# The small tiles of the variance are allocated behind the output tiles of an adaptive layer norm and feed-forward kernel

## The chip, the core and the metric

The kernel runs on one core of one Trainium2 chip. The metric is the time of one execution on the device, in microseconds (us). Several executions were timed, and one more was recorded by the profiler; both are given below. Differences of about 0.2% are the least that can be told from no change.

## What is computed

`x` is 128 batches of 128 channels by 1024 positions, in float32. Each batch goes through a projection whose weights and bias are chosen by a subject number, then through a layer norm over the 1024 positions, then through a product with the signs of a 1024 by 1024 weight matrix. The result is scaled, shifted and added to `x`.

```python
w = weights[subjects]                       # (128, 128, 128)
h = jnp.einsum('bct,bcd->bdt', x, w) + bias[subjects][:, :, None]
mean = jnp.mean(h, axis=-1, keepdims=True)
var = jnp.mean(jnp.square(h - mean), axis=-1, keepdims=True)
hn = (h - mean) * jax.lax.rsqrt(var + EPS) * ln_weight + ln_bias
out = jnp.einsum('bsk,ok->bso', hn, jnp.sign(weight))
x = x + out * jnp.max(jnp.abs(weight)) * gamma + beta
```

(In the kernel the 1024 positions of one batch stand along the free axis of `x`, and after the projection the 128 rows of `h_ps` stand for positions within a block of 128. The kernel's mapping of axes is the same before and after.)

## The kernel before

Each batch is one window of a software pipeline that is written out by hand: every engine has its own program, and semaphores with names such as `hi_done` and `big_read` join them. Most of the 128 windows run in loops whose bodies hold four windows.

For one batch:

- ScalarE (ACT) sums `xs` (L207), makes the negative mean (L210), and writes the centred batch to `xc` (L215). It later makes `hw` from `h` in eight pieces (L230), rounds it to `hi` (L222), and squares `h` into `sq` (L238).
- TensorE (PE) projects: eight matmuls with blocks of `xc` as the stationary operand and `subj_w` as the moving one, into `h_ps` (L278). Then comes one matmul of 64 columns with `fold` as the stationary and `sq_split` as the moving operand, into `var_ps` (L288). Then comes the large product (L308): 32 matmuls of 512 columns, with eight blocks of `hi` and eight of `lo` as stationary operands, each used for two halves of `signT`. `signT` is the moving operand and stays in SBUF for the whole kernel.
- VectorE (DVE) takes `h` out of PSUM (L387), makes `lo` (L403), sums the squares in chunks into `sq_turn` (L409) and splits the sums into `sq_split` (L414, L416), makes `var_own` and `var_eps` (L425), scales the large product into `scaled` (L367), adds `xs` into `ys` (L376), and shifts `xs` (L395).
- GpSimd (POOL) makes `rstd` from `var_eps` and `neg_half` (L572).
- SyncE (SP) issues the loads of `xs` and the stores of `ys`.

All SBUF tiles are allocated by `sb(...)` in the order in which the program names them, one behind the other, and stay where they are. `hi`, `lo`, `hw`, `h` and `xc` have two buffers of 4096 bytes per partition each. A block of 128 columns is 512 bytes, so the stationary operands of a product start 512 bytes apart. The moving operand of one matmul is 2048 bytes.

The last product, `last_large_product`, issues the same matmuls in another order: the half of `signT` is the outer loop there, so each matmul has another block of `signT` than the one before it.

Of the kernel before, what the change touches and what calls it, by code (L numbers as in the profile page):

```python
# [36 lines left out]
B, C, T = 128, 128, 1024  # L37
S = 8
P = 128
K = T // P  # L40
HALF = 512
Q = 32
# [4 lines left out]
def adaln_ffn(nc, x, subject, bias, cond_w, weight, gamma, beta, ln_w, ln_b, out):  # L47
    f32, f32r, bf16 = mybir.dt.float32, mybir.dt.float32r, mybir.dt.bfloat16
# [3 lines left out]
    with ctx:  # L52
        def sb(name, shape, dt=f32):
            return ctx.enter_context(nc.sbuf_tensor(name, shape, dt))
# [13 lines left out]
        lnw_t = sb("lnw_t", [P, K])  # L68
        lnb_t = sb("lnb_t", [P, K])
        subj_id = sb("subj_id", [1, B], mybir.dt.int32)  # L70
        fold = sb("fold", [P, P], f32r)
        fold_row = sb("fold_row", [P, Q])
        own_mean = sb("own_mean", [P, 2 * T // Q])
        own_row = sb("own_row", [P, P // Q])
        ident = sb("ident", [P, P], bf16)
        w_max = sb("w_max", [P, K])
        w_max_row = sb("w_max_row", [P, 1])
# [12 lines left out]
        hi = sb("hi", [P, 2, T], f32r)  # L90
        lo = sb("lo", [P, 2, T], f32r)
        sq = sb("sq", [P, T])
        sq_turn = sb("sq_turn", [P, T // Q])
        sq_split = sb("sq_split", [P, 2, 2, T // Q], f32r)
        var_own = sb("var_own", [P, 2 * T // Q])
        var_eps = sb("var_eps", [P, 2])
        rstd = sb("rstd", [P, 2])
        neg_half = sb("neg_half", [P, 1])
        scaled = sb("scaled", [P, T])
        ys = sb("ys", [P, 2, T])  # L100


        big_ps = ps("big_ps", [P, 2, T])
# [498 lines left out]
```

## Time and profile before

| | |
|---|---|
| median of 3 runs | 1232.96 us (1231.73 to 1233.41) |
| profiled execution | 1234.21 us |
| its span, first to last instruction | 1232.2 us |
| mean granted TensorE clock | 0.999 |
| busy share: PE, DVE, ACT, POOL | 99%, 81%, 73%, 15% |

A row of the timeline gives the start in us from the span's start, the duration of the merged group, the engine, the line, and the tiles (output, arrow, inputs). PEld is the load of a stationary operand into TensorE. The recorded duration of a matmul is longer than its distance to the next one, because matmuls are pipelined; the distance between starts tells what one costs.

### The profile page before, as it was taken

To read this page: it belongs to the slowest core of one execution; us is meant where nothing else is said; L and a number is where in the kernel's file an instruction comes from. 1 tells how busy PE (TensorE), PEld (TensorE's weight loads), DVE (VectorE), ACT (ScalarE), POOL (GpSimd) and SP (SyncE) were. 2 spreads that over 40 slices of the span, in tenths; PEclk is the share of its full clock that TensorE was granted. 3 is DMA by queue.
4 is the path that set the end of the run, shared out by engine and by line. 5 is a ranking of instruction groups with operands and counts; after the bars stand their busy time and mean duration, and the time that the engine had idled before them with its cause. 6 is when DMAs were issued, how large, how long until landed. Compare 5 with 4: busy or idle time off the path is not lost.

```text
span 1232.2 us, 20908 instructions
## 1 busy us (share of the span) xinstructions
PE 1214.8 (99%) x6368; PEld 1029.8 (84%) x6369; DVE 1000.3 (81%) x1311; ACT 902.0 (73%) x1802; POOL 186.5 (15%) x136
## 2 busy tenths in 40 slices
PE   6999999999999999999999999999999999999998
PEld 5788888888888888888888888888888888888886
DVE  7888788888878878888887887888888788788886
ACT  6677777777777777777777777777777777777773
POOL 0111111111111111111111111111111111111111
PEclk9999999999999999999999999999999999999999
DMA  7122332332332233233233233333323333332331
GB/s 273 69 103 103 124 114 102 117 122 102 104 133 103 102 125 113 102 117 121 102 105 133 102 102 126 112 102 117 121 102 106 132 102 102 125 113 102 118 121 68
DMA packets 41723, 140.65 MB, mean 114 GB/s; under 512 B 6385, under 2 KB 7410, under 8 KB 41714
## 3 DMA queue, kind: packets, MB, share of 16 engines
q1 hardware_dynamic: 39632, 140.53, 32.6%
q10 hardware_dynamic: 2082, 0.01, 0.1%
q8 instruction: 5, 0.08, 0.0%
q14 instruction: 4, 0.03, 0.0%
HBM read 73.41 MB, written 67.11 MB: 114 GB/s over the span
## 4 chain that ended last, share of the span: by engine, by line
PE 96%; DVE 2%; issue 1%; DMA 1%; ACT 1%; POOL 0%; SPq 0%; DVEq 0%
PE big_ps L308 77%; PE h_ps L278 18%; DMA w_rows<-in_L_ffn_weight 1%; DVE signT L433 0%; PE var_ps L288 0%; DVE h L387 0%; DVE lo L403 0%; DVE sq_turn L409 0%; DVE xs L395 0%; ACT hw L230 0%; ACT hi L222 0%; ACT w_sign L243 0%; DVE scaled L498 0%; DVE ys L376 0%; PE big_ps L330 0%
## 5 line engine op out<-in xcount | busy, mean ns | idle before, releaser
L308 PE MATMUL big_ps<-signT,hi 128*128 128x512 f32 x2064 | 661.1, 401 | 2.0 <-DVE signT L433 2.0
L308 PE MATMUL big_ps<-signT,lo 128*128 128x512 f32 x2064 | 648.7, 395 | 0.0
L308 PEld LDWEIGHTS big_ps<-signT,lo 128*128 128x128 f32 x2064 | 389.6, 189 | 91.8
L308 PEld LDWEIGHTS big_ps<-signT,hi 128*128 128x128 f32 x2064 | 380.2, 189 | 81.8 <-DVE signT L433 2.3
L230 ACT ACTIVATE hw<-h,lnw_t 128x128 f32<-128x128 f32 x1024 | 314.0, 389 | 133.3 <-DVE h L387 133.3
L572 POOL TENSOR_TENSOR rstd<-var_eps,neg_half 128x1 f32<-128x1 f32 x128 | 185.4, 1449 | 1003.0 <-DVE var_own L425 995.4
L403 DVE TENSOR_TENSOR lo<-hw,hi 128x1024 fp32r<-128x1024 f32 x129 | 158.1, 1226 | 151.0 <-ACT hi L222 151.0
L278 PEld LDWEIGHTS h_ps<-subj_w,xc 128*128 128x128 f32 x2048 | 249.7, 192 | 10.6
L207 ACT ACTIVATE x_copy<-xs 128x1024 f32<-128x1024 f32 x128 | 135.4, 1058 | 162.9 <-DMA xs<-in_x 162.9
L278 PE MATMUL h_ps<-subj_w,xc 128*128 x2048 | 250.4, 276 | 0.0
L387 DVE TENSOR_TENSOR h<-h_ps,bias_dev 128x1024 f32<-128x1024 f32 x128 | 156.8, 1225 | 46.2 <-PE h_ps L278 45.7
L367 DVE SCALAR_TENSOR_TENSOR scaled<-big_ps,rstd,out_gain 128x1024 f32<-128x1024 f32 x127 | 162.5, 1280 | 13.0 <-issue 10.7
L409 DVE TRANSPOSE_TENSOR_REDUCE sq_turn<-sq 128x32 f32<-128x1024 f32 x128 | 158.4, 1238 | 0.0
L395 DVE TENSOR_TENSOR xs<-xs,out_shift 128x1024 f32<-128x1024 f32 x128 | 156.0, 1220 | 0.0
L376 DVE TENSOR_TENSOR ys<-scaled,xs 128x1024 f32<-128x1024 f32 x127 | 154.4, 1216 | 0.0
L215 ACT ACTIVATE xc<-xs,x_mean_neg 128x1024 f32<-128x1024 f32 x128 | 147.4, 1151 | 6.5
L222 ACT ACTIVATE hi<-hw 128x1024 fp32r<-128x1024 f32 x129 | 136.9, 1061 | 4.1
L238 ACT ACTIVATE sq<-h 128x1024 f32<-128x1024 f32 x128 | 133.9, 1046 | 0.0
L288 PE MATMUL var_ps<-sq_split,fold 128*128 128x64 f32 x128 | 35.4, 276 | 2.3 <-DVE sq_split L416 2.3
L210 ACT ACTIVATE x_mean_neg<-x_sum 128x1 f32<-128x1 f32 x128 | 26.0, 203 | 4.0
L416 DVE TENSOR_TENSOR sq_split<-sq_turn,sq_split 128x32 fp32r<-128x32 f32 x128 | 24.5, 192 | 4.4
L425 DVE SCALAR_TENSOR_TENSOR var_own<-var_ps,own_mean 128x64 f32<-128x64 f32 x128 | 27.9, 218 | 0.0
(33 smaller groups left out, 136.2 us busy)
## 6 DMA issues: line engine op xcount, KB each, us to landing
xs<-in_x SPq DMA_DIRECT2D x128, 512.0 KB, 4.0
out<-ys SPq DMA_DIRECT2D x127, 512.0 KB, 2.9
w_rows<-in_L_ffn_weight SPq DMA_DIRECT2D x8, 512.0 KB, 7.9
subj_w<-in_L_cond_weights SPq DMA_DIRECT2D x1, 512.0 KB, 12.7
bias_dev<-in_fside_8xS SPq DMA_DIRECT2D x1, 512.0 KB, 13.3
out_gain<-in_L_ffn_gamma SPq DMA_DIRECT2D x1, 512.0 KB, 8.7
out_shift<-in_L_ffn_beta SPq DMA_DIRECT2D x1, 512.0 KB, 9.5
out<-ys SPq DMA_DIRECT2D x2, 256.0 KB, 2.0
```

Source lines behind the costliest of these rows:

```text
L215: nc.scalar.activation(xc[:, par, :], xs[:, u % UNROLL, :], ACT.Identity, bias=x_mean_neg[:, par:par + 1]).then_inc(centred, 1)
L222: nc.scalar.activation(hi[:, par, :], hw[:, par, :], ACT.Copy).then_inc(hi_done, 1)
L230: last = nc.scalar.activation(hw[:, par, k * P:(k + 1) * P], h[:, par, k * P:(k + 1) * P], ACT.Copy, scale=lnw_t[:, k:k + 1])
L278: last = nc.tensor.matmul(h_ps[:, k * P:(k + 1) * P], xc[:, par, k * P:(k + 1) * P], subj_w[:, bass.ds(s, 1), :].rearrange("c a d -> c (a ...
L308: return nc.tensor.matmul(big_ps[:, par, o:o + HALF], part[:, par, k * P:(k + 1) * P], signT[:, k, o:o + HALF], start=(k == 0 and part is hi),
L367: nc.vector.scalar_tensor_tensor(scaled[:], big_ps[:, par, :], rstd[:, par:par + 1], out_gain[:], ALU.mult, ALU.mult).then_inc(big_read, 1)
L376: nc.vector.tensor_tensor(ys[:, u % 2, :], scaled[:], xs[:, u % UNROLL, :], ALU.add)\
L387: nc.vector.tensor_tensor(h[:, par, :].rearrange("p (k d) -> p k d", k=K), h_ps[:].rearrange("p (k d) -> p k d", k=K), bias_dev[:, bass.ds ...
L395: nc.vector.tensor_tensor(xs[:, u % UNROLL, :], xs[:, u % UNROLL, :], out_shift[:], ALU.add).then_inc(shifted, 1)
L403: nc.vector.tensor_tensor(lo[:, par, :], hw[:, par, :], hi[:, par, :].bitcast(f32), ALU.subtract).then_inc(lo_done, 1)
L409: nc.vector.tensor_reduce(sq_turn[:], sq[:].rearrange("p (n d) -> p n d", d=Q), AX.X, ALU.add, apply_transpose=True).then_inc(sq_turned, 1)
L572: nc.gpsimd.tensor_tensor(rstd[:, par:par + 1], var_eps[:, par:par + 1], neg_half[:], ALU.pow).then_inc(rstd_done, 1)
```

## The change

The tiles `fold`, `fold_row`, `own_mean`, `own_row`, `sq_turn`, `sq_split` and `var_own` are allocated last, behind `ys`. `neg_half` moves forward to the place ahead of `ident`, and `var_eps` and `rstd` stay in front of `scaled`. Nothing else is edited. Every engine has the same instructions in the same order, with the same semaphores, shapes and types; only the SBUF addresses in them differ.

```diff
@@ -68,10 +68,7 @@
         lnw_t = sb("lnw_t", [P, K])
         lnb_t = sb("lnb_t", [P, K])
         subj_id = sb("subj_id", [1, B], mybir.dt.int32)
-        fold = sb("fold", [P, P], f32r)
-        fold_row = sb("fold_row", [P, Q])
-        own_mean = sb("own_mean", [P, 2 * T // Q])
-        own_row = sb("own_row", [P, P // Q])
+        neg_half = sb("neg_half", [P, 1])
         ident = sb("ident", [P, P], bf16)
         w_max = sb("w_max", [P, K])
         w_max_row = sb("w_max_row", [P, 1])
@@ -90,14 +87,17 @@
         hi = sb("hi", [P, 2, T], f32r)
         lo = sb("lo", [P, 2, T], f32r)
         sq = sb("sq", [P, T])
+        var_eps = sb("var_eps", [P, 2])
+        rstd = sb("rstd", [P, 2])
+        scaled = sb("scaled", [P, T])
+        ys = sb("ys", [P, 2, T])
+        fold = sb("fold", [P, P], f32r)
+        fold_row = sb("fold_row", [P, Q])
+        own_mean = sb("own_mean", [P, 2 * T // Q])
+        own_row = sb("own_row", [P, P // Q])
         sq_turn = sb("sq_turn", [P, T // Q])
         sq_split = sb("sq_split", [P, 2, 2, T // Q], f32r)
         var_own = sb("var_own", [P, 2 * T // Q])
-        var_eps = sb("var_eps", [P, 2])
-        rstd = sb("rstd", [P, 2])
-        neg_half = sb("neg_half", [P, 1])
-        scaled = sb("scaled", [P, T])
-        ys = sb("ys", [P, 2, T])
```

The addresses in the two built programs, in bytes from a partition's start:

| tile | before | after | moved by | before mod 512 | after mod 512 |
|---|---|---|---|---|---|
| `signT`, `subj_w`, `bias_dev`, `out_gain`, `out_shift` | 16512 and on | same | 0 | 128 | 128 |
| `xs` | 116672 | 115776 | -896 | 448 | 64 |
| `xc` | 133056 | 132160 | -896 | 448 | 64 |
| `h`, `hw`, `hi`, `lo`, `sq` | `hi` 161792 | `hi` 160896 | -896 | 0 | 128 |
| `fold` | 66240 | 193728 | +127488 | 192 | 192 |
| `sq_split` | 182400 | 194784 | +12384 | 128 | 224 |
| `scaled`, `ys` | `ys` 187360 | `ys` 185536 | -1824 | 480 | 192 |

## Rows read from the trace of the kernel before

**Rows 1.** The page, part 1: busy time, share and instructions of each engine.
```profile
span 1232.2 us, 20908 instructions
PE 1214.8 (99%) x6368; PEld 1029.8 (84%) x6369; DVE 1000.3 (81%) x1311; ACT 902.0 (73%) x1802; POOL 186.5 (15%) x136
```

**Rows 2.** The page, part 4: the chain that ended last, by engine.
```profile
PE 96%; DVE 2%; issue 1%; DMA 1%; ACT 1%; POOL 0%; SPq 0%; DVEq 0%
```

**Rows 3.** Busy time by stretch, three stretches of ten windows; TensorE's clock behind POOL.
```profile
100.00:193.33 93.33, 93.33 (x492) 79.27 (x491) 76.08 (x101) 69.64 (x141) 14.63 (x10) 1.00 0.32 112
600.00:693.33 93.33, 93.33 (x492) 79.26 (x491) 76.05 (x101) 69.68 (x142) 14.63 (x11) 1.00 0.32 112
1000.00:1093.33 93.33, 93.33 (x492) 79.26 (x491) 76.14 (x101) 69.70 (x141) 14.63 (x10) 1.00 0.33 112
```

**Rows 4.** Timeline of TensorE over one window: start us, us, what.
```profile
600.18 0.62 PE L308 MATMUL big_ps<-signT,hi 128*128 128x512 f32 x2
600.64 0.64 PE L308 MATMUL big_ps<-signT,lo 128*128 128x512 f32 x2
601.11 0.62 PE L308 MATMUL big_ps<-signT,hi 128*128 128x512 f32 x2
...
603.43 0.62 PE L308 MATMUL big_ps<-signT,lo 128*128 128x512 f32 x2
603.89 1.95 PE L278 MATMUL h_ps<-subj_w,xc 128*128 x16
605.60 0.28 PE L288 MATMUL var_ps<-sq_split,fold 128*128 128x64 f32 x1
605.71 0.72 PE L308 MATMUL big_ps<-signT,hi 128*128 128x512 f32 x2
606.26 0.62 PE L308 MATMUL big_ps<-signT,lo 128*128 128x512 f32 x2
...
615.04 0.72 PE L308 MATMUL big_ps<-signT,hi 128*128 128x512 f32 x2
```

**Rows 5.** Timeline of the other engines in the same window.
```profile
604.12 0.19 DVE L416 TENSOR_TENSOR sq_split<-sq_turn,sq_split 128x32 fp32r<-128x32 f32 x1
605.25 1.15 ACT L215 ACTIVATE xc<-xs,x_mean_neg 128x1024 f32<-128x1024 f32 x1
...
610.82 1.23 DVE L403 TENSOR_TENSOR lo<-hw,hi 128x1024 fp32r<-128x1024 f32 x1 [1.20 <-ACT hi L222]
```

**Rows 6.** Timeline of TensorE in the last product, whose matmuls stand apart.
```profile
1220.82 0.40 PE L308 MATMUL big_ps<-signT,lo 128*128 128x512 f32 x1
1221.06 0.39 PE L308 MATMUL big_ps<-signT,hi 128*128 128x512 f32 x1
1221.29 0.39 PE L308 MATMUL big_ps<-signT,lo 128*128 128x512 f32 x1
...
1227.79 0.40 PE L308 MATMUL big_ps<-signT,lo 128*128 128x512 f32 x1
```

**Rows 7.** Timeline of TensorE in an early window.
```profile
53.38 0.30 PE L288 MATMUL var_ps<-sq_split,fold 128*128 128x64 f32 x1 [2.03 <-DVE sq_split L416]
...
55.31 1.05 PE L308 MATMUL big_ps<-signT,lo 128*128 128x512 f32 x2
56.16 1.05 PE L308 MATMUL big_ps<-signT,hi 128*128 128x512 f32 x2
57.02 1.05 PE L308 MATMUL big_ps<-signT,lo 128*128 128x512 f32 x2
```

**Rows 8.** Busy time by stretch, the same place; TensorE's clock behind POOL.
```profile
55.30:57.80 2.50, 2.50 (x7) 1.97 (x6) 2.50 (x5) 2.50 (x7) 0.80 (x1) 0.50 0.00 2
```

**Rows 9.** Timeline of the weight loads.
```profile
603.67 1.98 PEld L278 LDWEIGHTS h_ps<-subj_w,xc 128*128 128x128 f32 x16
605.57 0.19 PEld L288 LDWEIGHTS var_ps<-sq_split,fold 128*128 128x128 f32 x1
605.68 0.30 PEld L308 LDWEIGHTS big_ps<-signT,hi 128*128 128x128 f32 x2
606.03 0.42 PEld L308 LDWEIGHTS big_ps<-signT,lo 128*128 128x128 f32 x2
```

**Rows 10.** Groups of instructions by line: busy us, mean ns, idle before and its releaser.
```profile
L395 DVE TENSOR_TENSOR xs<-xs,out_shift 128x1024 f32<-128x1024 f32 x128 | 156.0, 1220 | 0.0
L376 DVE TENSOR_TENSOR ys<-scaled,xs 128x1024 f32<-128x1024 f32 x127 | 154.4, 1216 | 0.0
```

## The prediction

> **What bounds the kernel now.** I read the busy shares first, then the chain of waits, then three stretches of ten windows, and then one window in the timeline. TensorE is busy for 1214.8 of 1232.2 us [rows 1], and 96% of the chain that ended last is its own work [rows 2]. Those two views say where to look, but a share is an average, so the stretches matter more: at 100, 600 and 1000 us TensorE is busy for 93.33 of 93.33 us, at a clock of 1.00, while VectorE has 76 us and ScalarE 70 us of work [rows 3]. The steady part is thus TensorE from end to end, with no gap that another engine could open or close.
>
> One window lasts from the large product's start at 605.71 to the next one's at 615.04, which is 9.33 us [rows 4]. The projection takes 605.60 - 603.89 = 1.71 us of it, the small matmul of the variance 0.11 us, and the 32 matmuls of the large product the remaining 7.51 us. Inside the product, the seven pairs from 600.18 to 603.43 take 3.25 us, so one matmul costs 3.25 / 14 = 0.2321 us. There are 4128 of them, about 958 us or 78% of the span. Only their cost, or that of the projection, can move the total by more than a fraction of a per cent.
>
> How late the others are decides whether a faster TensorE would keep what it gains. `sq_split` is ready at 604.12 + 0.19 = 604.31 [rows 5], and the weight load for its matmul begins at 605.57 [rows 9]: 1.26 us to spare. `lo` is ready at 612.05 for a product that begins at 615.04, 2.99 us to spare. `xc` is ready at 606.40 [rows 5] for a projection at 603.89 + 9.33 = 613.22. All three would have to grow by over a microsecond per window before TensorE waited.
>
> **The change part by part.** Nothing is added, removed or reordered on any engine. What moves is addresses, in four groups.
>
> (1) `hi`, `lo` and `xc`, TensorE's stationary operands, move by -896 bytes. That is 7 x 128, so their place within 128 bytes stays what it was; within 512 bytes `hi` and `lo` go from 0 to 128, where `signT` stands before and after. Does the cost of a matmul depend on that? The trace has a lot of different addresses in it already. The 32 matmuls of a window step through 16 stationary blocks, 512 bytes apart, and 16 moving pieces, 2048 bytes apart, and the two buffers alternate. If the cost hung on a bit of the address at or above 512 for the stationary operand, or 2048 for the moving one, some pairs would be slower than others. The pairs come 0.46 and 0.47 us apart all through [rows 4], which is rounding and 0.01 us of scatter. The last product orders the same matmuls otherwise, with another block of `signT` each time, and takes 1227.79 - 1220.82 = 6.97 us for 30 steps, 0.2323 us each [rows 6]. Same cost, other order. So addresses from 512 bytes up don't matter here, and those below 128 don't change. What is left untested is the stationary operand's place in steps of 128 within 512, against the moving one's.
>
> For that place there is an argument, though no row. The load of 128 float32 columns, 512 bytes, costs 1.71 / 16 = 0.107 us where loads follow each other [rows 4], and the moving operand runs through 2048 bytes in 0.232 us. The weight read therefore covers all 512 bytes of such a period once, and the moving read does four rounds of it meanwhile or after. Wherever the two begin, each meets the other at every distance within the 512 bytes. A meeting that costs something would be shifted in time, not removed. I take 0 for this term. Its bounds from the rows: below, the excess over what the columns alone take. After a wait of 2.03 us for `sq_split` in an early window the granted clock fell to its lower level, 1.2 GHz [rows 7, 8], and there pairs stand 56.16 - 55.31 = 0.85 and 57.02 - 56.16 = 0.86 us apart [rows 7], 0.427 us a matmul, which is 512 columns at 1.2 GHz. At 2.4 GHz that is 0.2133 us, so 0.2323 - 0.2133 = 0.019 us of every matmul is something other than columns, and losing all of it saves 4128 x 0.019 = 78 us. Above, a matmul whose weight load isn't hidden: the first of a product takes (606.26 - 605.71) - 0.232 = 0.318 us, since its load begins at 605.68, just ahead of it [rows 4, 9]. At that price for all, 4128 x 0.086 = 355 us more. The second is far away, as nothing delays a load here; the value nearest to the rows is the 0.2323 us that two orders of addresses share.
>
> That the excess is there at full clock and absent at half clock says that something with a fixed rate, outside the array, supplies the data. It may be the memory. This is why I don't put the chance of an effect at nothing.
>
> For such data the Trainium skill ("TensorE: Matmul & The Clock Gate", Back-to-back issue gap) gives N / 2.4 + 2.5 ns at full clock, 215.8 ns for 512 columns; by it 16.5 ns of the 232.3 measured here are unexplained, and if the addresses caused them and the change cured them, the estimate would be 1233 - 68 = 1165 us. The same page (Step-by-step: what each phase is for) holds that TensorE has two independent SBUF read ports and that loading the next weights doesn't take bandwidth from the running matmul; by that, the result is no change, and no run here shows it yet.
>
> (2) The projection's stationary `xc` goes from 448 to 64 within 512 bytes, so each block crossed such a boundary before and still does. Its 16 loads fill 1.71 us at 0.107 us each [rows 4], which is 128 columns at 1.2 GHz; they leave no room for a gain. I take 0. If they lost one tenth, 0.17 us a window would be 22 us in all.
>
> (3) `fold` keeps its place within 512 bytes. `sq_split` now starts at 32 within 64 bytes where it started at 0, and is read by one matmul of 64 columns per window. That matmul holds TensorE for 605.71 - 605.60 = 0.11 us [rows 4]. Zero below; if it doubled, 128 x 0.11 = 14 us. I take 0, since VectorE's tiles show no such price: before the change `scaled` and `ys` are the tiles at 32 within 64 bytes, and the addition that reads one and writes the other takes 1216 ns, while the one over `xs` and `out_shift`, both at 0, takes 1220 [rows 10].
>
> (4) VectorE, ScalarE, GpSimd and the transfers get other addresses too. Whatever they gain is worth nothing, as they wait for TensorE; a loss is covered by the 1.26 us in front of `sq_split`, up to 1.26 / 7.6 = 17% of VectorE's work per window [rows 3]. Such a loss isn't in sight in rows 10. I take 0.
>
> The sum: 0 + 0 + 0 + 0 on a span of 1232.2 us. The profiled execution took 1234.21 us, 2.0 us around its span, and lies 1.25 us above the median of the runs. So the forecast for the median is 1233.0 us.
>
> **The rivals.**
>
> *A quarter of the excess goes.* If reads of the two operands hinder each other only within the same block of 128 bytes out of 512, then a shift by one such block changes about a quarter of what that costs: 4128 x 0.019 / 4 = 19.6 us, giving 1213. The excess speaks for it, and that half clock has none; the equal cost in two orders doesn't speak against it, as neither order touches this bit. The argument from the full sweep does.
>
> *All of the excess goes.* Then a matmul costs 0.2133 us and the time is 1233 - 78 = 1155. The window would be 8.72 us, and `sq_split` would still be 0.65 us early, so all of it would reach the end. It asks that one block's difference explains everything.
>
> *Slower, by the same meeting.* After the change `hi`, `lo` and `signT` all start at 128 within 512 bytes, and the weight load starts at the same time as the matmul ahead of it (606.03 [rows 9]; two matmuls at 605.71 and 606.26 with one at about 606.03 between them [rows 4]). Both reads would begin at the same place of the period, where they were 128 bytes apart. If that costs a quarter of the excess more, the time is 1253; if each matmul takes the 0.24 us that the longest single steps show (1220.82 to 1221.06 [rows 6]), it is 1233 + 4128 x 0.0077 = 1265. It decides as soon as a matmul takes over 0.6 ns more, which is 2.5 us in all.
>
> *The change doesn't do what it says.* It does: the built addresses differ, and are listed above.
>
> **How the numbers follow.** No change, 1233 within 0.2%: 0.61, which is the likeliest, as two orders of operands cost the same. A quarter gone, 1213 to 1230: 0.11. All or most gone, 1155 to 1213: 0.08. Slower by up to a quarter, 1236 to 1253: 0.13, `sq_split`'s 14 us within it. Slower beyond that: 0.07. Faster by over 0.2% is 0.19, slower 0.20. About 0.2%, 2.5 us, is the least that a measurement of this kernel can tell from no change. The range 1213 to 1253 holds 0.61 + 0.11 + 0.13 = 0.85; leaving out either side's quarter would leave out more than 2 in 10.
>
> **What would show it right or wrong.** In the profile after, pairs of matmuls in the product should stand 0.46 to 0.47 us apart, the window should last 9.33 us, and stretches of 93.33 us should again hold 492 matmuls with TensorE busy throughout. If pairs stand 0.43 us apart, or 0.48, the place within 512 bytes matters, and term (1) was wrong. If the projection no longer takes 1.71 us, or the variance's matmul 0.11 us, it was (2) or (3). If TensorE waits for `sq_split`, then (4) was. Should the time move with all of these unchanged, look at the first 60 us, where TensorE does wait for others.

## The result and the profile after

The changed kernel takes 1214.78 us (median of 4 runs, 1214.16 to 1216.01), against 1232.44 us for the kernel before in the same measurement (1231.73 to 1233.41). The ratio is 0.9858, with a 95% interval of 0.9845 to 0.9871: 1.4% faster, 17.7 us. The forecast was no change.

The page after, its span and part 1 (busy us, share, instructions), which answers to [rows 1]:

```profile
span 1212.3 us, 20908 instructions
PE 1194.9 (99%) x6368; PEld 1025.6 (85%) x6369; DVE 997.3 (82%) x1311; ACT 902.2 (74%) x1802; POOL 186.6 (15%) x136
```

The same number of instructions, and TensorE still busy for 99%. The 20 us came out of TensorE's own work (1214.8 to 1194.9), not out of a wait. Next is the busy time by stretch, the same stretch as the second line of [rows 3], and then three stretches of ten of the new, shorter windows:

```profile
600.00:693.33 93.33, 93.33 (x498) 80.23 (x497) 77.11 (x102) 70.74 (x142) 14.63 (x10) 1.00 0.33 118
...
100.00:191.93 91.93, 91.93 (x491) 79.05 (x491) 75.85 (x101) 69.70 (x140) 14.64 (x10) 1.00 0.32 114
600.00:691.93 91.93, 91.93 (x492) 79.06 (x491) 75.85 (x100) 69.68 (x141) 14.63 (x10) 1.00 0.32 114
1000.00:1091.93 91.93, 91.93 (x491) 79.05 (x491) 75.84 (x101) 69.69 (x140) 14.63 (x10) 1.00 0.32 114
```

A stretch of 93.33 us holds 498 matmuls where it held 492. Ten windows take 91.93 us in place of 93.33, so a window takes 9.193 us in place of 9.333. The timeline of TensorE over one window shows where, beside [rows 4]:

```profile
602.40 1.95 PE L278 MATMUL h_ps<-subj_w,xc 128*128 x16
604.10 0.28 PE L288 MATMUL var_ps<-sq_split,fold 128*128 128x64 f32 x1
604.21 0.71 PE L308 MATMUL big_ps<-signT,hi 128*128 128x512 f32 x2
604.76 0.62 PE L308 MATMUL big_ps<-signT,lo 128*128 128x512 f32 x2
605.22 0.63 PE L308 MATMUL big_ps<-signT,hi 128*128 128x512 f32 x2
605.68 0.62 PE L308 MATMUL big_ps<-signT,lo 128*128 128x512 f32 x2
606.15 0.62 PE L308 MATMUL big_ps<-signT,hi 128*128 128x512 f32 x2
606.60 0.62 PE L308 MATMUL big_ps<-signT,lo 128*128 128x512 f32 x2
607.06 0.61 PE L308 MATMUL big_ps<-signT,hi 128*128 128x512 f32 x2
607.51 0.62 PE L308 MATMUL big_ps<-signT,lo 128*128 128x512 f32 x2
607.96 0.62 PE L308 MATMUL big_ps<-signT,hi 128*128 128x512 f32 x2
...
611.14 0.61 PE L308 MATMUL big_ps<-signT,lo 128*128 128x512 f32 x2
611.59 1.61 PE L278 MATMUL h_ps<-subj_w,xc 128*128 x13
```

The projection takes 604.10 - 602.40 = 1.70 us and the variance's matmul 0.11 us, as before. The large product takes 611.59 - 604.21 = 7.38 us, and took 7.52. It also has a shape of its own now. Until 607.06 the pairs stand 0.45 to 0.47 us apart, much as before. From there to the end, nine pairs from 607.06 to 611.14 take 4.08 us, 0.2267 us a matmul, and every pair is alike. The 0.140 us that a window saves make 17.9 us in 128 windows, close to the measured 17.7.

A row of two matmuls hides what the single ones do. From the starts of single matmuls in the two traces, to the nanosecond, these are the steps from one to the next, behind the first step of a product:

| product | steps, ns |
|---|---|
| before | 232, 228, 230, 232, 241, 233, 231, then the same seven again, to the end |
| before, last product (halves of `signT` in the outer loop) | 240, 232, 228, 230, 232, 241, 233, 231, and so on: the same seven, entered elsewhere |
| after | 233, 236, 224, 231, 236, 228, 232, 231, then 226 or 227 to the end |
| after, last product | 232, 231, then 226 or 227 to the end |

All windows but the first few of a trace show the same series within 2 ns. The addresses can't make a series of seven: `signT`'s half changes with every matmul, or after sixteen in the last product, `hi` and `lo` alternate after two, or one in the last product, and the place within 512 bytes is the same for all 32. So a matmul's own addresses don't settle what it costs: something carries over from one to the next. Before the change these delays go round for ever; after it they die down to a steady, shorter step.

The two profiled spans differ by 19.9 us. Of these, the 2 us over 17.9 are no gain of the change. In the profile of before the clock fell to 1.2 GHz for seven matmuls of an early window [rows 7, 8]. After the change TensorE waited there too, 1.61 us for `sq_split` where it had been 2.03, but kept its clock. First the timeline, then the same place in the view of stretches (TensorE's clock behind POOL, here 1.00):

```profile
52.30 0.30 PE L288 MATMUL var_ps<-sq_split,fold 128*128 128x64 f32 x1 [1.61 <-DVE sq_split L416]
...
55.28 0.62 PE L308 MATMUL big_ps<-signT,hi 128*128 128x512 f32 x2
55.73 0.61 PE L308 MATMUL big_ps<-signT,lo 128*128 128x512 f32 x2
```

```profile
55.30:57.80 2.50, 2.50 (x13) 2.07 (x12) 1.68 (x4) 2.47 (x10) 1.46 (x1) 1.00 0.48 180
```

Among the experiments' profiles some have this dip and some haven't, whatever their layout. The experiment that puts the large tiles back to where they were before has none and a span of 1229.2 us. So it isn't part of what the addresses do.

The other engines stayed early enough. Timeline of VectorE in the window above, beside [rows 5]:

```profile
602.77 0.19 DVE L416 TENSOR_TENSOR sq_split<-sq_turn,sq_split 128x32 fp32r<-128x32 f32 x1
```

`sq_split` is ready at 602.96 for a matmul at 604.10, 1.14 us to spare where it had been 1.29 before its matmul at 605.60.

### The profile page after: what moved, and what is told of

The parts are those of the page before. It is cut to its first block, busy times and chain, and to the rows that moved or that the text cites. A ratio compares the mean times of both kernels' runs of the same rounds, so it can differ in the third digit from the quotient of the medians.

```text
span 1212.3 us, 20908 instructions
## 1 busy us (share of the span) xinstructions
PE 1194.9 (99%) x6368; PEld 1025.6 (85%) x6369; DVE 997.3 (82%) x1311; ACT 902.2 (74%) x1802; POOL 186.6 (15%) x136
## 4 chain that ended last, share of the span: by engine, by line
PE 95%; DVE 2%; ACT 1%; issue 1%; DMA 1%; POOL 0%; SPq 0%; DVEq 0%; ACTq 0%
PE big_ps L308 76%; PE h_ps L278 18%; DMA w_rows<-in_L_ffn_weight 1%; DVE signT L433 0%; DVE h L387 0%; PE var_ps L288 0%; ACT hw L230 0%; DVE lo L403 0%; DVE sq_turn L409 0%; ACT hi L222 0%; DVE xs L395 0%; ACT w_sign L243 0%; DVE scaled L498 0%; DVE ys L376 0%; PE big_ps L330 0%
## 5 line engine op out<-in xcount | busy, mean ns | idle before, releaser
L308 PE MATMUL big_ps<-signT,hi 128*128 128x512 f32 x2064 | 651.8, 396 | 2.1 <-DVE signT L433 2.1
L308 PE MATMUL big_ps<-signT,lo 128*128 128x512 f32 x2064 | 638.9, 390 | 0.0
```

Of the source, the lines that this page charges most:

```text
L308: return nc.tensor.matmul(big_ps[:, par, o:o + HALF], part[:, par, k * P:(k + 1) * P], signT[:, k, o:o + HALF], start=(k == 0 and part is hi),
```

## The experiments

"Distance" is below the start of a block of `hi` or `lo` minus the start of a piece of `signT`, as a remainder of 256 bytes (the first four runs suggest 256, but don't show it). It is 128 before the change and 0 after it. Within 512 bytes it is 384 before and 0 after. Each kernel's large product was measured in its own trace: its median duration from its first matmul to the projection, and the mean of the thirty steps from its second matmul to its thirty-second, over all windows but the first few. The first step is left out: it takes 0.30 to 0.32 us (0.23 us with narrow weights).

### Which tile, and its place or its distance

*Only `hi` and `lo` move by 128 bytes* (with `sq` and what lies behind):

```diff
+        pad_a = sb("pad_a", [P, 32])
         hi = sb("hi", [P, 2, T], f32r)
         lo = sb("lo", [P, 2, T], f32r)
```

> The kernel before with an unused tile of 128 bytes in front of hi, so that hi, lo and what lies behind them stand 128 bytes further and xc, fold and signT stay. Theory 'distance' (the place of hi and lo against signT within 512 bytes sets the cost of a matmul): distance 0 as after the change, matmuls 0.227 us apart, about 1215 us. Theory 'place' (the place of hi and lo alone within 512 bytes): the same, about 1215 us. Theory 'other tiles' (xc, fold, sq_split or the output tiles bring the gain): 0.2323 us apart and 1232 us.

*All large tiles back, the small ones stay behind* (on the changed kernel):

```diff
+        pad_a = sb("pad_a", [P, 224])
         w_rows = sb("w_rows", [P, K, T])
```

> The changed kernel with an unused tile of 896 bytes in front of w_rows, so that w_rows, xs, xc, h, hw, hi, lo and sq stand again at the addresses of before, while the small tiles of the variance stay behind the output tiles. 'Distance' and 'place': the gain is gone, 1232 us, 0.2323 us a matmul. 'Other tiles': 1215 us as long as it is fold, sq_split or var_own that matter.

*Every tile by 128 bytes*:

```diff
+        pad_a = sb("pad_a", [P, 32])
         signT = sb("signT", [P, K, T], f32r)
```

> The kernel before with an unused tile of 128 bytes in front of signT: every tile moves by 128, so hi and lo stand at 128 within 512 as after the change, signT at 256, and the distance between them is that of before. 'Distance': 1232 us, 0.2323 us a matmul. 'Place': 1215 us, 0.227 us a matmul.

*`hi` and `lo` by 256 bytes*: `pad_a` of `[P, 64]` in front of `hi`.

> The kernel before with an unused tile of 256 bytes in front of hi: hi and lo at 256 within 512, 128 bytes past signT's place. If the distance matters in a period of 256 bytes, this is before again: 1232 us and 0.2323 us. If the period is 512, it is a new point, anywhere from 0.2133 us a matmul (1155 us) to 0.24 (1265 us).

Measured: 1215.08 us for the first, ratio 0.9851 with an interval of 0.9835 to 0.9867; 1231.75 us for the second, ratio 0.999 (0.998 to 0.9999); 1234.14 and 1232.82 us for the third and fourth, one time each beside 1233.01 for the kernel before. The stretches from 600 to 693.33 us, in the order of the four runs:

```profile
600.00:693.33 93.33, 93.33 (x498) 80.22 (x497) 77.02 (x102) 70.86 (x142) 14.64 (x10) 1.00 0.34 117
```

```profile
600.00:693.33 93.33, 93.33 (x492) 79.32 (x491) 76.10 (x102) 69.68 (x140) 14.65 (x10) 1.00 0.33 113
```

```profile
600.00:693.33 93.33, 93.33 (x491) 79.20 (x491) 76.02 (x100) 69.60 (x141) 14.59 (x11) 1.00 0.32 112
```

```profile
600.00:693.33 93.33, 93.33 (x492) 79.20 (x491) 75.96 (x101) 69.61 (x141) 14.63 (x10) 1.00 0.32 112
```

Only the first reaches 498 matmuls. So moving `hi` and `lo` by 128 bytes brings all of the gain, and moving the small tiles brings none: with the large tiles back, the gain is gone. (`sq` and what lies behind it moved too in the first run. A run further below moves `lo` and all behind it by the same 128 bytes, with `hi` left where it was, and gains nothing.) The third run holds `hi` and `lo` at their new place within 512 bytes and the time is that of before, as `signT` moved along: 7.53 us a product in 122 of 127 windows. So it is the distance between the two operands, and not the place of either. The fourth has a distance of 128 where before had -128, and behaves alike, down to the seven steps. That fits a period of 256 bytes. It would fit as well a period of 512 bytes in which 128 to either side costs the same. The run that tells them apart, both tiles 256 bytes further than after the change, was not made.

### How the cost goes with the distance

Eight more distances were made with unused bytes in front of `hi` (32, 64, 96, 192), with `lo` alone moved, and for steps below 32 bytes with a slice, here for 16:

```diff
-        hi = sb("hi", [P, 2, T], f32r)
-        lo = sb("lo", [P, 2, T], f32r)
+        hi = sb("hi", [P, 2 * T + 4], f32r)[:, 4:].rearrange("p (a t) -> p a t", a=2)
+        pad_b = sb("pad_b", [P, 56])
+        lo = sb("lo", [P, 2 * T + 4], f32r)[:, 4:].rearrange("p (a t) -> p a t", a=2)
```

(2 in place of 4 for distance 8. For 240, `pad_c` of `[P, 56]` in front of `hi` besides; for 248, that and 6 in place of 4.) A tile starts on a multiple of 32 bytes in these programs, as their addresses show, so `lo` now starts 8192 + 32 + 224 = 8448 bytes behind `hi`. That is a multiple of 256 and not of 512: in these four kernels `hi` and `lo` have one distance within 256 bytes, but two within 512. And 240 and 248 lie 16 and 8 bytes in front of `signT`'s place, as the expectations say, only if the period is 256; within 512 bytes `hi` stands 240 and 248 behind it.

> The kernel before with 64 unused bytes in front of hi. Runs so far: the place of hi and lo against signT counts in a period of 256 bytes; distance 128 gives 1232 us and a repeating series of seven steps between 0.228 and 0.241 us, distance 0 gives 1215 us and a steady 0.2267 us. This one is distance 192. Theory 'halves' (only the 128-byte half counts, since both reads start on the same half or not): a start inside a half behaves as neither, a cost between 0.227 and 0.2323 us, 1215 to 1232 us. Theory 'meeting point' (narrow banks, and what counts is when in the stream the reads meet): any cost, and it may fall below 0.2267 us.

> 192 unused bytes in front of hi: distance 64. 'Halves': like distance 192, between the two known times. 'Meeting point': a cost of its own, unlike that of distance 192.

> 32 unused bytes in front of hi: distance 160. 'Halves': nearer to 1232 us than distance 192 is. 'Meeting point': a cost of its own.

> 96 unused bytes in front of hi: distance 224, that is 32 bytes before signT's place. 'Halves': nearer to 1215 us than distance 192 is. 'Meeting point': a cost of its own, which may lie below 1215 us.

> The kernel before with 128 unused bytes in front of lo alone: hi at distance 128 from signT, lo at distance 0 within 256. If each load pays its own distance: half way, 0.2296 us a matmul, about 1223 us. If the cost hangs on the series of loads as a whole (each matmul begins where the one before left it): some other time between 1213 and 1237 us, and a series of steps unlike both.

> The changed kernel with hi and lo 16 bytes further, so at distance 16. 'Meeting point' with narrow banks: a cost of its own; distance 0 gives 0.2267 us, distance 224 0.2333. If the reads go by lines wider than 16 bytes: as distance 0, 1215 us. It may be below 1215 us.

> The changed kernel with hi and lo at distance 240, 16 bytes in front of signT's place. If the good place at distance 0 is wider than one line of 16 bytes on this side, 0.227 to 0.230 us and 1213 to 1225 us. If distance 0 is a single favourable point, about 0.233 us and 1235 us, as at distances 16 and 224.

> The changed kernel with hi and lo at distance 8. If the memory is read in pieces of 16 bytes, the weight read crosses from piece to piece two columns earlier, and the time lies between 1215 us and the 1236 us of distance 16; if the piece is 8 bytes or less, it is a point of its own.

> The changed kernel with hi and lo at distance 248, 8 bytes in front of signT's place. If the cost changes smoothly between distance 240 and 0: 0.227 to 0.228 us a matmul and 1213 to 1217 us, the same as after the change. If it depends on how the weight read's pieces of 16 bytes fall, as distance 8 did (0.2307 us): 1220 to 1230 us. A better place would be below 1212 us.

| distance | within 512 bytes | large product, us | mean step, us | time, us |
|---|---|---|---|---|
| 0 (the change) | 0 | 7.38 | 0.2279 | 1214.78 |
| 0 (`hi`, `lo` moved alone) | 0 | 7.38 | 0.2280 | 1215.08 |
| 8 | `hi` 8, `lo` 264 | 7.47 | 0.2307 | 1227.08 |
| 16 | `hi` 16, `lo` 272 | 7.56 | 0.2333 | 1235.60 |
| 64 | 64 | 7.55 | 0.2332 | 1235.59 |
| 128 (before) | 384 | 7.52 | 0.2322 | 1232.44 |
| 128 (by 256 bytes) | 128 | 7.53 | 0.2326 | 1232.82 |
| 160 | 416 | 7.55 | 0.2337 | 1236.85 |
| 192 | 448 | 7.43 | 0.2293 | 1221.16 |
| 224 | 480 | 7.55 | 0.2333 | 1235.92 |
| 240 | `hi` 240, `lo` 496 | 7.40 | 0.2278 | 1216.07 |
| 248 | `hi` 248, `lo` 504 | 7.55 | 0.2332 | 1235.42 |
| `hi` 128, `lo` 0 | `hi` 384, `lo` 0 | 7.54 | 0.2331 | 1235.37 |

Except for the two kernels at 0, the kernel before and 248, each time is that of one run; runs of the kernel before lie between 1231.1 and 1235.5 us. What makes the single runs usable is the trace. A product's duration repeats within 0.02 us in nearly every window (at distance 240 it is 7.36, 7.39 or 7.40 us), and it orders the kernels much as the times do. Distance 248 has eleven runs: ratio 1.0022, interval 1.0013 to 1.0031, so slower than before by 0.2%.

Three things follow. The theory of "halves" falls: distances 64, 160 and 224 lie above both ends, not between them. The cost isn't smooth either. In the kernels with one distance within 512 bytes it goes from 0.2337 us at 416 to 0.2293 at 448, 0.2333 at 480 and 0.2279 at 512, which is 0. And 8 bytes more, from 240 to 248, turn one of the best into one of the worst, against both branches of the expectation for 248. Third, the cost of `hi` and `lo` doesn't add up one by one: with one at 128 and the other at 0 the step isn't the mean of the two (0.2301), but 0.2331, above either. This fits a carry-over from one matmul to the next, as the series of seven shows it. In the mixed kernel the steps repeat in eights: 232, 241, 240, 235, 228, 230, 227, 227 ns. Nor is it locking as such that makes a kernel fast: distance 64 settles after one step and 248 after eight, both at 233 ns. In the mixed kernel's timeline the pairs stand 0.46, 0.48, 0.47 and 0.45 us apart, where the changed kernel has equal ones:

```profile
606.01 0.63 PE L309 MATMUL big_ps<-signT,lo 128*128 128x512 f32 x2
606.47 0.64 PE L309 MATMUL big_ps<-signT,hi 128*128 128x512 f32 x2
606.95 0.62 PE L309 MATMUL big_ps<-signT,lo 128*128 128x512 f32 x2
607.42 0.62 PE L309 MATMUL big_ps<-signT,hi 128*128 128x512 f32 x2
607.87 0.62 PE L309 MATMUL big_ps<-signT,lo 128*128 128x512 f32 x2
```

### Whose cost it is

Next the reads themselves were changed. These kernels compute another product, as their expectations say; the number of their instructions is the same.

```diff
-                return nc.tensor.matmul(big_ps[:, par, o:o + HALF], part[:, par, k * P:(k + 1) * P],
-                                        signT[:, k, o:o + HALF], start=(k == 0 and part is hi),
+                return nc.tensor.matmul(big_ps[:, par, o:o + HALF], part[:, par, k * P + 32:k * P + 32 + 1].broadcast_to([P, P]),
+                                        signT[:, k, o + 0:o + 0 + 1].broadcast_to([P, HALF]), start=(k == 0 and part is hi),
```

> The changed kernel, with each matmul of the large product reading one column of signT 512 times and one column of hi or lo 128 times, in place of 512 and 128 columns; so the product that is computed is another one. Neither read moves through SBUF, and the two columns stand 128 bytes apart within 256. Theory 'meeting point' (the weight read and the moving read delay each other where they meet): they never meet, so a matmul takes 0.2133 us or little over, 1155 to 1170 us. Theory 'own cost' (the 19 ns over the columns belong to the moving read or the load by itself, and the distance only adds the few ns between 0.227 and 0.234): 0.224 us or more, 1205 us or more.

The next has `k * P` in place of `k * P + 32`:

> The same as the run before it in this list, but the two columns stand at the same place within 256 bytes (in different tiles). 'Meeting point': the reads are together for the whole load, so it is the slowest of all, well above 0.234 us a matmul. 'Own cost': as the other.

Then each of the two edits alone (`signT` fixed; `hi` and `lo` fixed):

> The changed kernel, with signT read at one column 512 times in each matmul of the large product (another product than the reference's), while hi and lo are read as ever. 'Both together' (the excess over 0.2158 us comes from two reads that step through the same banks): 0.2158 us a matmul, 1176 us. 'The weight read alone': 0.2267 us, 1215 us.

> The changed kernel, with one column of hi or lo read 128 times in each weight load (another product than the reference's), while signT is read as ever. 'Both together': 0.2158 us, 1176 us. 'The moving read alone': 0.2267 us or more, 1215 us or more.

And short weight reads, which also leave out three quarters of what a matmul writes:

```diff
-                return nc.tensor.matmul(big_ps[:, par, o:o + HALF], part[:, par, k * P:(k + 1) * P],
+                return nc.tensor.matmul(big_ps[:32, par, o:o + HALF], part[:, par, k * P:k * P + 32],
```

> The changed kernel, with only the first 32 of 128 columns of each block of hi and lo loaded and multiplied in the large product, so three quarters of its output are left out; signT is read as ever. 'Through the weight reads': the time in which both reads go on is a quarter, so of the excess of 0.011 to 0.018 us some 0.003 to 0.005 us is left: 0.219 to 0.221 us a matmul, 1187 to 1195 us. 'The moving read by itself': 0.226 us or more, 1212 us or more.

| reads | mean step, us | large product, us | time, us |
|---|---|---|---|
| both fixed, 128 bytes apart | 0.2158 | 6.99 | 1175.90 |
| both fixed, same place | 0.2158 | 6.99 | 1176.33 |
| `signT` fixed, weights step | 0.2158 | 6.99 | 1174.78 |
| weights fixed, `signT` steps | 0.2307 | 7.48 | 1225.13 |
| 32 of 128 weight columns, `signT` steps | 0.2314 | 7.41 | 1218.37 |

(With the weights fixed a product takes 7.42, 7.48 or 7.50 us from window to window.) Both expectations for the two fixed reads were missed: 0.2158 us lies above the 0.2133 "or little over", with its 1155 to 1170 us, and far below 0.224, and reading at the same place wasn't the slowest.

Timelines of one product with `signT` fixed, and of one with narrow weights:

```profile
602.64 0.68 PE L308 MATMUL big_ps<-signT,hi 128*128 128x512 f32 x2
603.16 0.59 PE L308 MATMUL big_ps<-signT,lo 128*128 128x512 f32 x2
603.59 0.59 PE L308 MATMUL big_ps<-signT,hi 128*128 128x512 f32 x2
...
609.20 0.59 PE L308 MATMUL big_ps<-signT,lo 128*128 128x512 f32 x2
609.63 1.95 PE L278 MATMUL h_ps<-subj_w,xc 128*128 x16
```

```profile
606.56 0.62 PE L308 MATMUL big_ps<-signT,hi 128*32 128x512 f32 x2
607.02 0.62 PE L308 MATMUL big_ps<-signT,lo 128*32 128x512 f32 x2
607.47 0.63 PE L308 MATMUL big_ps<-signT,hi 128*32 128x512 f32 x2
...
611.64 0.62 PE L308 MATMUL big_ps<-signT,lo 128*32 128x512 f32 x2
```

With the moving read fixed, the pairs stand 0.43 us apart: 14 pairs from 603.16 to 609.20 take 6.04 us, 0.2157 us a matmul. That holds wherever the weights are, stepping or not. So the weight read costs nothing by itself. With the moving read stepping, 11 to 18 ns more are spent on each matmul than with `signT` fixed, even when each load reads one column of its block 128 times, and even when only a quarter of them is read. The expectation that narrow weights would cut the excess to a quarter was missed: 15.6 ns of it stayed. The excess goes with the stepping read of `signT`; the weight read beside it shifts it by a few ns, up or down. The theory of the "meeting point" in its plain form, that the reads delay each other where they meet, is wrong in two more places: both reads at the same fixed place cost nothing, and a fixed weight read still leaves 15 ns. Two things stay open. A fixed read also makes all values of an operand the same, and no run separates that from the address; with fixed weights, at least, equal values didn't take the excess away. And whether the moving read would cost 0.23 us with no weight read at all was not tried, since each matmul here loads its own weights.

The times in this table hide a part of the gain. With `signT` fixed a window takes 8.805 us, 0.388 us less than after the change, which would be 50 us in 128 windows; the kernel gained 1214.78 - 1174.78 = 40 us. Most of the rest went where the prediction saw no danger. In every fourth window TensorE now waits for VectorE's `sq_split`, here for 0.16 us before the weight load, and such windows last 9.04 us. First the timeline, then the view of waits (us in total, times, the longest):

```profile
611.30 0.19 DVE L416 TENSOR_TENSOR sq_split<-sq_turn,sq_split 128x32 fp32r<-128x32 f32 x1
...
611.55 0.19 PEld L288 LDWEIGHTS var_ps<-sq_split,fold 128*128 128x128 f32 x1 [0.16 <-DVE sq_split L416]
```

```profile
PEld var_ps L288 <- DVE sq_split L416: 11.0, 35, 2.4
```

After the change there are two such waits, 2.7 us in all. So VectorE's room ends near 8.8 us a window, and a still faster product would no longer arrive in full.

The Trainium skill ("TensorE: Matmul & The Clock Gate", Back-to-back issue gap) gives N / 2.4 + 2.5 ns for the gap between matmuls at full clock, 215.8 ns for 512 columns. With `signT` fixed this case measures 215.8, in full agreement. With `signT` stepping it measures 227 to 234, and the measurement decides: that is what a float32r product of this kind should be planned with. The Trainium skill (the same page, Step-by-step: what each phase is for) holds that loading the next weights takes no SBUF bandwidth from the running matmul. The run of short weight reads agrees: with a quarter of the load a matmul took 231.4 ns, no less than the 227.9 with all of it. That doesn't make the two reads independent: their distance alone is worth 1.4% here.

None of the kernels that compute the whole product was faster than distance 0.

## Why the prediction was wrong

**What bounds the kernel: right.** TensorE alone, with the gain arriving in full at the end, since the others still had over a microsecond to spare per window.

**Term (1), `hi`, `lo` against `signT`: wrong, and this is the step that failed.** It was taken as 0 and measured -17.9 us. Its first half holds: steps of 512 bytes in the stationary operand and 2048 in the moving one change nothing, as the same seven steps in both orders show, and the step that the trace had never tried was named, the place of `hi` and `lo` in steps of 128 within 512. The second half is the error: that each read meets the other at every distance, so that a meeting is shifted and not removed. This treats each matmul as a fresh start. The traces show a series instead, and which series the matmuls fall into hangs on the distance: seven steps between 228 and 241 ns before, some nine uneven ones and then a steady 0.2267 us after. The mixed kernel (0.2331 where 0.2301 would be the mean) shows the same. The sign was there to be read. The pairs at 0.46 and 0.47 us were put down to "rounding and 0.01 us of scatter", but in single matmuls this is no scatter: it is the series of seven, the same in every window. The bounds of the term, -78 and +355 us, did hold, but the value 0 was backed by an argument and not by a row. "Two orders cost the same" was a row, and didn't bear on the bit that moves, as the text said itself.

**The excess as a warning: right, and given too little weight.** That 0.019 us a matmul is there at full clock and not at half clock was read as something outside the array that supplies the data. In the runs with `signT` fixed it is gone, all but the last 2.5 ns (215.8 against 213.3). With such an unexplained excess on the bounding engine, and a change that moves just its operands, "no effect" wasn't worth 0.61.

**The rivals.** "A quarter of the excess goes", 1213 us, comes near the measured time, 1214.78. That is luck, as its mechanism doesn't hold: with an overlap of blocks of 128 bytes a shift by less than a block would cost something in between, and the row of distances goes up and down within one. "All of the excess goes" didn't happen, and no distance tried came under 0.2278 us as a mean. Its remark that all of such a gain would reach the end, with `sq_split` still 0.65 us early in a window of 8.72 us, is wrong too: at 8.805 us TensorE waited for `sq_split` 35 times. "Slower" would have been right for other shifts: at distance 16, 160 or 224 `hi` and `lo` made the kernel 2.4 to 3.4 us slower, by single runs of each and of the kernel before beside it, and with longer steps in the trace.

**Terms (2), (3) and (4): right.** The projection still takes 1.70 us and the matmul of the variance 0.11 us, with `xc` and `sq_split` at new places, and the run with only the small tiles moved gives 1231.75 us, 0.1% from before.

**The range** took in the result, near its lower end, in a part that had been given 0.11.

## What to carry to other kernels

Where float32r matmuls with 512 moving columns bound a kernel, allocation order is a knob: the distance between the stationary and the moving operand within 512 bytes was worth up to 1.8% here (1214.8 to 1236.9 us, the second by one run), and it costs one unused tile to try. Pin it on purpose, as any small tile allocated in front of an operand changes it. And when the bounding instruction costs more than its columns, find whose cost that is (here one run with a fixed operand) before judging a change that touches the operand; a symmetry argument on one instruction doesn't hold for a stream whose delays carry over from one to the next.

## What was not expected of the hardware

- The distance's effect is neither smooth nor monotonic: 240 gives 0.2278 us, 248 gives 0.2332, 0 gives 0.2279, 8 gives 0.2307, 16 gives 0.2333.
- Identical matmuls, back to back at full clock, cost between 228 and 241 ns in a fixed series of seven. After the change a product needs some nine matmuls until its steps settle at 0.2267 us; the mean is 0.2279.
- With the moving operand read at one fixed column, a matmul of 512 columns takes 0.2158 us. The kernel is 40 us faster by it than at distance 0; most windows are shorter by an amount that would make 50 us in all, but VectorE doesn't keep up in every one.
- Before and after the change the other engines' reads and the transfers leave no mark on the product: it takes 7.52 us in 123 of 127 windows before, and 7.38 us in 124 after.
- What the memory does within 512 bytes is not settled, nor whether the pattern repeats after 256. The runs show a table and the series, not a mechanism.
